# LayerNorm's reciprocal root and the landmark norms by a GpSimd power instruction in place of ScalarE's square root with Newton steps

## The chip, the cores and the metric

The kernel runs on the 8 cores of one Trainium2 chip. The time is the device time of one execution in microseconds, that of the slowest core. Each pair of cores takes one of four sequences of 256 tokens; both cores of a pair compute all 256 tokens through most layers, and each finishes 128 of them. There is no communication between cores.

## The reference

With x of 4 x 256 tokens of width 256, the reference is six residual steps, each on a LayerNorm of x without scale and shift:

```
def _layernorm(x, axis=-1, eps=1e-05):
    m = jnp.mean(x, axis=axis, keepdims=True)
    v = jnp.var(x, axis=axis, keepdims=True)
    return (x - m) / jnp.sqrt(v + eps)

x = x + 0.5 * _L0_ffn_ref(_layernorm(x), ...)     # 16 experts, sigmoid gate, top 4, and a shared expert
x = x + _L0_attn_ref(_layernorm(x), ...)          # causal attention with rotary embedding
x = x + 0.5 * _L0_ffn_ref(_layernorm(x), ...)     # the same experts and weights again
x = x + 0.5 * _L1_ffn_ref(_layernorm(x), ...)     # linear layer with 8 low-rank experts, top 2
x = x + _L1_attn_ref(_layernorm(x), ...)          # local attention, and landmark tokens for all
x = x + 0.5 * _L1_ffn_ref(_layernorm(x), ...)     # the linear layer again
```

The landmark tokens are the third with the highest score:

```
norm = jnp.linalg.norm(x, axis=-1)
mean = jnp.mean(x, axis=1, keepdims=True)
mnorm = jnp.linalg.norm(mean, axis=-1)
div = -jnp.sum(x * mean, axis=-1) / (norm * mnorm + 1e-06)
score = ALPHA * norm + (1.0 - ALPHA) * div
```

## The kernel before

Each core holds its 256 tokens as two tiles of 128 partitions (NT = 2). The five engines each run a program written out by hand, in the order in which the calls stand, and meet through semaphores. The stages are `moe[0]`, `rope`, `moe[1]`, `lora[0]`, `mark`, `lora[1]`, for the six lines of the reference; in the last a core has only its own 128 tokens, so one tile and one column.

Weights of the expert layers come in 25 chunks. ScalarE casts a chunk to bf16 (`w_hi`, inside `split`), GpSimd subtracts that from the chunk to get the low half (`w_lo`, three instructions a chunk, 24 chunks), and VectorE does both for chunk 1. TensorE multiplies high by high, high by low and low by high. The halves are kept in SBUF, and the second expert layer uses them again.

A LayerNorm begins in `ln_vector` on VectorE: statistics (`bn_stats`, `bn_aggr`) of the two tiles, then the reciprocal root, then `xn`. ScalarE computes the square root in `ln_scalar`. VectorE takes its reciprocal y and improves it by one Newton step, y (1.5 - 0.5 v y y), one small instruction for each column and one to combine. `lnt` holds these small columns. TensorE meanwhile runs `keep_warm(15)` (`WARM_LN`; 6 in the last, none in the first stage): products of 512 columns that nothing reads. Behind them in its order are four transposes (line 276), two for each half of the columns, the first and third on tile 0 and the others on tile 1, then another filler product. ScalarE copies one half out of PSUM and VectorE the other, with a high half (`xT_hi`) taken by ScalarE in the expert layers.

ScalarE's functions live in tables, one of which is active; a change of function needs a load. The loads are placed by hand (`preload_act_table`) or ahead of the first instruction that needs another table.

In the landmark stage `mark` VectorE sums the squares of each token (`sqn`), ScalarE takes their root and, from the mean that TensorE leaves in PSUM, the squared norm `sqm` and its root. VectorE in `landmarks` repairs both roots by a Newton step of its own, takes the dots of tokens with the mean (`dot_of`), computes the score `sco` and spreads it (`spread`) for TensorE to transpose; each core ranks all tokens by counting, and the result sets `own_mask`, which the scores of the attention wait for. GpSimd in `mark_pool` subtracts the high halves of keys and values. The query weights of this stage are scaled once, on GpSimd, early.

## Time and profile before

| | us |
|---|---|
| median of 3 runs (210.8 to 212.19) | 211.12 |
| the profiled execution | 211.04 |
| its span, first to last instruction, slowest core (core 3) | 209.2 |
| the spans of the other cores | 207.6 to 208.9 |
| TensorE busy / VectorE / ScalarE / GpSimd on core 3 | 189.5 / 143.5 / 114.9 / 58.6 |

The profile is of one execution, on its slowest core. Its own time is 1.8 us above its span, and within 0.1 of the median. The mean granted clock of TensorE was 0.958 on this core and up to 0.991 on others.

### The profile page before, as it was taken

What the parts mean: (1) busy time and instruction counts of PE and PEld (TensorE: products, weight loads), DVE (VectorE), ACT (ScalarE), POOL (GpSimd) and SP (SyncE); (2) the same over time, 40 slices, a digit from 0 to 9 for tenths busy, and PEclk for the clock granted to TensorE, in tenths of its full rate; (3) what the DMA queues carried; (4) which work ended last, traced back from release to release, by engine and by line L of the source; (5) the groups of instructions that cost most, each with busy time, mean ns of one, the idle gap of its engine ahead of it and who ended that gap; (6) DMA issues with size and microseconds to landing.
All of it is one profiled execution on the core that took longest, in us unless ns stands there. A gap on an engine that the chain in (4) does not pass through costs nothing.

```text
span 209.2 us, 4306 instructions; the slowest of 8 cores (207.6 to 209.2 us)
## 1 busy us (share of the span) xinstructions
PE 189.5 (91%) x1612; PEld 143.3 (68%) x1612; DVE 143.5 (69%) x403; ACT 114.9 (55%) x254; POOL 58.6 (28%) x87
## 2 busy tenths in 40 slices
PE   7399799999999999897999999999999999797864
PEld 2178688888876454576559888888876747356542
DVE  3479969576677497998277755545567569888552
ACT  2576939667435258898346342332346235779540
POOL 0479999999950005000000000000000001610000
PEclk9758999999999999999699999999999999999988
DMA  4999986699000000000000000000000000000000
GB/s 91 287 295 338 334 216 177 181 291 297 21 0 3 0 2 0 3 0 3 0 2 3 0 3 0 3 2 3 0 0 0 3 0 0 2 3 0 5 0 25
DMA packets 4773, 13.55 MB, mean 65 GB/s; under 512 B 656, under 2 KB 1296, under 8 KB 4624
## 3 DMA queue, kind: packets, MB, share of 16 engines
q1 hardware_dynamic: 4752, 13.27, 21.6%
q8 instruction: 13, 0.21, 0.4%
q14 instruction: 8, 0.07, 0.1%
HBM read 13.14 MB, written 0.13 MB: 63 GB/s over the span
## 4 chain that ended last, share of the span: by engine, by line
PE 65%; DVE 16%; ACT 8%; POOL 3%; issue 3%; DMA 3%; SPq 1%; DVEq 0%; ACTq 0%
PE pp L473 30%; PE pp L508 14%; PE pp L267 6%; POOL w_lo L1256 3%; DVE scratch L632 3%; DVE nmax L626 3%; DMA scratch<-in_wall 3%; PE pp L1208 2%; ACT scratch L675 2%; PE pp L787 2%; ACT scratch L666 2%; PE pp L905 2%; PE pp L276 1%; PE pp L732 1%; PE pp L468 1%
## 5 line engine op out<-in xcount | busy, mean ns | idle before, releaser
L473 PE MATMUL pp<-xT_hi,w_hi 128*128 128x256 bf16 x200 | 55.2, 280 | 3.1 <-ACT xT_hi L422 1.7
L473 PE MATMUL pp<-xT_hi,w_lo 128*128 128x256 bf16 x200 | 55.1, 279 | 0.0
L473 PE MATMUL pp<-xT_lo,w_hi 128*128 128x256 bf16 x200 | 54.7, 279 | 0.0
L1256 POOL TENSOR_TENSOR w_lo<-scratch,w_hi 128x256 bf16<-128x256 f32 x72 | 50.1, 733 | 9.5 <-ACT w_hi L1267 9.5
L431 ACT ACTIVATE silu<-pp 128x256 f32<-128x256 f32 x50 | 19.0, 381 | 35.9 <-PE pp L473 35.9
L322 DVE TENSOR_TENSOR QKT<-silu,pp 128x256 f32<-128x256 f32 x44 | 18.4, 419 | 22.2 <-ACT silu L431 22.0
L508 PE MATMUL pp<-w_hi,ghi 128*128 128x256 bf16 x100 | 27.2, 272 | 0.8 <-DVE glo L334 0.8
L508 PE MATMUL pp<-w_hi,glo 128*128 128x256 bf16 x100 | 27.2, 272 | 0.0
L508 PE MATMUL pp<-w_lo,ghi 128*128 128x256 bf16 x100 | 27.2, 272 | 0.0
L334 DVE TENSOR_TENSOR glo<-g,ghi 128x256 bf16<-128x256 f32 x50 | 26.4, 528 | 0.4
L1131 POOL MEMSET V<- 128x16 bf16 x1 | 0.2, 168 | 92.1 <-DVE xTf L284 92.1
L440 ACT ACTIVATE ghi<-g 128x256 bf16<-128x256 f32 x50 | 20.5, 411 | 9.3 <-DVE g L327 7.0
L473 PEld LDWEIGHTS pp<-xT_hi,w_hi 128*128 128x128 bf16 x200 | 19.6, 100 | 7.5 <-ACT xT_hi L422 3.2
L267 PE MATMUL pp<-w_hi 128*128 128x512 bf16 x96 | 23.5, 379 | 0.0
L473 PEld LDWEIGHTS pp<-xT_hi,w_lo 128*128 128x128 bf16 x200 | 20.1, 100 | 2.8
L473 PEld LDWEIGHTS pp<-xT_lo,w_hi 128*128 128x128 bf16 x200 | 20.1, 101 | 2.6
L327 DVE TENSOR_TENSOR g<-QKT,pp 128x256 f32<-128x256 f32 x44 | 18.2, 413 | 4.6 <-PE pp L522 4.6
L1267 ACT ACTIVATE w_hi<-scratch 128x768 bf16<-128x768 f32 x24 | 20.0, 836 | 1.7 <-DMA scratch<-in_wall 1.7
L666 ACT ACTIVATE scratch<-pp,nmax 128x256 f32<-128x256 f32 (+1 forms) x48 | 17.5, 493 | 2.9 <-DVE nmax L626 2.9
L267 PEld LDWEIGHTS pp<-w_hi 128*128 128x128 bf16 x96 | 9.2, 98 | 8.8
L626 DVE TENSOR_REDUCE nmax<-pp 128x4 f32<-128x1024 f32 (+1 forms) x12 | 12.4, 1039 | 2.9 <-PE pp L732 2.9
L745 PE MATMUL pp<-cf,scratch 128*128 128x128 f32 x80 | 12.0, 278 | 1.6 <-DVE scratch L632 1.5
(182 smaller groups left out, 306.6 us busy)
## 6 DMA issues: line engine op xcount, KB each, us to landing
scratch<-in_wall SPq DMA_DIRECT2D x25, 384.0 KB, 7.2
wm<-in_wmisc SPq DMA_DIRECT2D x1, 2312.0 KB, 14.8
cf<-in_const_f SPq DMA_DIRECT2D x1, 353.0 KB, 6.4
x<-in_x SPq DMA_DIRECT2D x2, 128.0 KB, 2.2
cb<-in_const_bf SPq DMA_DIRECT2D x1, 224.0 KB, 6.5
...
```

The source lines that it names most:

```text
L267: nc.tensor.matmul(ps, src[:, 0:P], src[:, P:P + 512], start=True, stop=True)
L322: nc.vector.tensor_tensor(u_s[n % (2 * SLOTS)], silu_s[n % SLOTS], h3(n), ALU.mult).then_inc(S["h_free"], 1)
L327: nc.vector.tensor_tensor(g_s[n % SLOTS], u_s[n % (2 * SLOTS)], psC, ALU.mult).then_inc(S["g"], 1)
L334: nc.vector.tensor_tensor(glo_s[s], g_s[n % SLOTS], ghi_s[s], ALU.subtract).then_inc(S["glo"], 1)
L431: nc.scalar.activation(silu_s[n % SLOTS], h1(n), ACT.Silu).then_inc(S["silu"], 1)
L440: nc.scalar.activation(ghi_s[n % G_SLOTS], g_s[n % SLOTS], ACT.Copy).then_inc(S["ghi"], 1)
L473: return nc.tensor.matmul((h1(c), h3(c))[m], w[:, at], xs[:, k * SEQ:(k + 1) * SEQ], start=first, stop=last, skip_group_check=(c == 0))
L508: mm = nc.tensor.matmul(psY[q], tile(g[s], q, P), w[:, at], start=(c == 0 and n == 0), stop=(c == CH - 1 and n == 2))
L626: nc.vector.tensor_reduce(m, src.rearrange("p a (c k) -> p a c k", c=2), axis=AX, op=ALU.max, negate=True).then_inc(S["nmax"], 1)
L666: e = nc.scalar.activation(Pr[q][:, (2 * a + c) * nk:(2 * a + c + 1) * nk], psS[q][:, a * 512 + c * nk:a * 512 + (c + 1) * nk], ACT.Exp, b ...
L1256: nc.gpsimd.tensor_tensor(w_lo[:, at], tile(w_stage[c % STAGES], m), w_hi[:, at], ALU.subtract).then_inc(w_lo_done, 1)
L1267: nc.scalar.activation(w_hi[:, c * CW:(c + 1) * CW], w_stage[c % STAGES], ACT.Copy).then_inc(w_hi_done, 1)
```

## The change

The root moves from ScalarE to GpSimd, as one instruction `pow` that raises the variance plus eps to -0.5, column by column; the exponents are constants. VectorE adds eps ahead of it, and its reciprocal and Newton steps go. The two roots of the landmark stage are GpSimd's `pow` with 0.5, and their Newton steps go; the score's constants lose the factors that made up for the missing halves. ScalarE loses the square roots and with them the table loads around them: the first table loaded is the sigmoid's, and the exponential's is loaded once for the last three stages. The scaling of the query weights is written in `rope_pool` instead of `mark_pool`. `WARM_LN` and all other counts of filler products stay.

```diff
@@ -231,22 +231,10 @@
                 link.free(nc.vector.bn_stats(tile(stats, q, 6), tile(src, q)))
             link.wait()
             for q in range(n):
-                aggr = nc.vector.bn_aggr(tile(mv, q, 2), tile(stats, q, 6))
-                if q < n - 1:
-                    link.free(aggr)
-            aggr.then_inc(ln_var, 1)
+                link.free(nc.vector.bn_aggr(tile(mv, q, 2), tile(stats, q, 6)))
             link.wait()
-            dve.wait_ge(ln_var, S.place + 1)
-
-            at = slice(0, n)
-            link(nc.vector.tensor_scalar(half_ve[:, at], variances(n), EPS, -0.5, ALU.add, ALU.mult))
+            nc.vector.tensor_scalar(var_eps[:, 0:n], variances(n), EPS, None, ALU.add).then_inc(ln_var, 1)
             dve.wait_ge(ln_root, S.place + 1)
-            link(nc.vector.reciprocal(ry[:, at], root[:, at]))
-            for q in range(n):
-                c = slice(q, q + 1)
-                link.free(nc.vector.scalar_tensor_tensor(rt[:, c], ry[:, c], ry[:, c], half_ve[:, c], ALU.mult, ALU.mult))
-            link.wait()
-            link(nc.vector.scalar_tensor_tensor(rstd[:, at], rt[:, at], 1.5, ry[:, at], ALU.add, ALU.mult))
             for q in range(n):
                 nc.vector.tensor_scalar(tile(xn, q), tile(src, q), mv[:, 2 * q:2 * q + 1], rstd[:, q:q + 1],
                                         ALU.subtract, ALU.mult).then_inc(S["xn"], 1)
@@ -255,9 +243,10 @@
 
             return lambda k: dve.wait_ge(S["x_new"], k + 1)
 
-        def ln_scalar(act, S, n=NT):
-            act.wait_ge(ln_var, S.place + 1)
-            nc.scalar.activation(root[:, 0:n], variances(n), ACT.Sqrt, bias=c_("eps")).then_inc(ln_root, 1)
+        def ln_pool(pool, S, n=NT):
+
+            pool.wait_ge(ln_var, S.place + 1)
+            nc.gpsimd.tensor_tensor(rstd[:, 0:n], var_eps[:, 0:n], c_("minus_half")[:, 0:n], ALU.pow).then_inc(ln_root, 1)
 
         def keep_warm(products, ps=bank[0], src=w_hi):
 
@@ -412,9 +401,8 @@
 
         def moe_scalar(act, S, split):
 
-            ln_scalar(act, S)
+            nc.scalar.preload_act_table(ACT.Sigmoid)
             split(range(0, 1))
-            nc.scalar.preload_act_table(ACT.Sigmoid)
             for k in range(KT):
                 act.wait_ge(S["tp"], k + 1)
                 if k:
...
@@ -933,11 +920,15 @@
             core_tensor(pe, S, rope_core, lambda j: cb_("causal"), w_("proj0"), lead)
 
         def rope_pool(pool, S):
+            ln_pool(pool, S)
             nc.gpsimd.memset(V.rearrange("p (n c) -> p n c", c=VW)[:, :, HD:HD + 1], 1.0).then_inc(S["v_one"], 1)
 
             pool.wait_ge(S["k_hi"], NT)
             val, hi, lo = rope_key(1)
             nc.gpsimd.tensor_tensor(lo, val, hi, ALU.subtract).then_inc(S["k_lo"], 1)
+            pool.wait_ge(ld_wm, 16)
+            wq = w_("qkv1").rearrange("p (k n) -> p k n", k=KT)[:, :, 0:D]
+            nc.gpsimd.tensor_scalar(wq, wq, HD ** -0.5, None, ALU.mult).then_inc(wq_scaled, 1)
 
 
         mark_psT = bank[6], bank[7]
@@ -983,12 +974,7 @@
         def landmarks(dve, S):
 
 
-            a, b_, sco, more, ties, newton = tcol[4:10]
-            newton_m = newton[:, 0:1]
-            dve.wait_ge(S["roots"], 1)
-            link(nc.vector.reciprocal(newton, norm_))
-            link(nc.vector.tensor_tensor(newton, newton, sqn, ALU.mult))
-            link(nc.vector.tensor_tensor(norm_, newton, norm_, ALU.add))
+            a, b_, sco, more, ties = tcol[4:9]
 
             def dot_of(q):
                 link.free(nc.vector.scalar_tensor_tensor(junk[2 + q], tile(xn, q), 1.0, psMean, ALU.mult, ALU.mult,
@@ -996,16 +982,12 @@
 
             dve.wait_ge(S["sqm"], 1)
             dot_of(0)
+            dot_of(1)
             dve.wait_ge(S["roots"], 2)
-            link.free(nc.vector.reciprocal(newton_m, mnorm))
-            dot_of(1)
-            link.wait()
-            link(nc.vector.tensor_tensor(newton_m, newton_m, sqm, ALU.mult))
-            link(nc.vector.tensor_tensor(mnorm, newton_m, mnorm, ALU.add))
-            link(nc.vector.tensor_scalar(a, norm_, mnorm, 4 * SEQ * 1e-6, ALU.mult, ALU.add))
+            link(nc.vector.tensor_scalar(a, norm_, mnorm, SEQ * 1e-6, ALU.mult, ALU.add))
             link(nc.vector.reciprocal(a, a))
-            link(nc.vector.scalar_tensor_tensor(b_, dot, -4 * (1.0 - ALPHA), a, ALU.mult, ALU.mult))
-            link(nc.vector.scalar_tensor_tensor(sco, norm_, ALPHA / 2, b_, ALU.mult, ALU.add))
+            link(nc.vector.scalar_tensor_tensor(b_, dot, -(1.0 - ALPHA), a, ALU.mult, ALU.mult))
+            link(nc.vector.scalar_tensor_tensor(sco, norm_, ALPHA, b_, ALU.mult, ALU.add))
 
             spread = [P, NT, P]
             wide = lambda c: c.rearrange("p (t c) -> p t c", c=P)
@@ -1036,14 +1018,9 @@
             nc.vector.tensor_tensor(own_mask[:, 0:P], far, cb_("own_mask")[:, 0:P], ALU.add).then_inc(S["mask"], 1)
 
         def mark_scalar(act, S):
-            ln_scalar(act, S)
             take_xT(act_copy, act, S, mark_psT, 0)
-            act.wait_ge(S["sq"], NT)
-            nc.scalar.activation(norm_, sqn, ACT.Sqrt).then_inc(S["roots"], 1)
             act.wait_ge(S["mean"], 1)
             nc.scalar.activation(rot[0][:, 0:D], psMean, ACT.Square, accum_out=sqm).then_inc(S["sqm"], 1)
-            act.wait_ge(S["sqm"], 1)
-            nc.scalar.activation(mnorm, sqm, ACT.Sqrt).then_inc(S["roots"], 1)
             def key_high(q):
                 act.wait_ge(S["kv"], q + 1)
                 nc.scalar.activation(tile(kvf, q), psKV[q], ACT.Copy).then_inc(S["kvf"], 1)
...
@@ -1124,9 +1100,11 @@
             core_tensor(pe, S, mark_core, mask_of, w_("proj1"), lead)
 
         def mark_pool(pool, S):
-            pool.wait_ge(ld_wm, 16)
-            wq = w_("qkv1").rearrange("p (k n) -> p k n", k=KT)[:, :, 0:D]
-            nc.gpsimd.tensor_scalar(wq, wq, HD ** -0.5, None, ALU.mult).then_inc(S["wq"], 1)
+            ln_pool(pool, S)
+            pool.wait_ge(S["sq"], NT)
+            nc.gpsimd.tensor_tensor(norm_, sqn, c_("half"), ALU.pow).then_inc(S["roots"], 1)
+            pool.wait_ge(S["sqm"], 1)
+            nc.gpsimd.tensor_tensor(mnorm, sqm, c_("half")[:, 0:1], ALU.pow).then_inc(S["roots"], 1)
             pool.wait_ge(S["xtf"], KT)
             nc.gpsimd.memset(V[:, 0:NT * KVH * VW].rearrange("p (n c) -> p n c", c=VW)[:, :, HD:HD + 1], 1.0).then_inc(S["v_one"], 1)
             for q in range(NT):
...
@@ -1249,6 +1225,8 @@
 
         @block.gpsimd
         def _(pool):
+            pool.wait_ge(ld_ident, 16)
+            ln_pool(pool, moe[0])
             for n, c in enumerate(c for c in range(CH) if c != BY_VECTOR):
                 pool.wait_ge(w_hi_done, n + 1)
                 for m in range(3):
@@ -1256,7 +1234,10 @@
                     nc.gpsimd.tensor_tensor(w_lo[:, at], tile(w_stage[c % STAGES], m), w_hi[:, at],
                                             ALU.subtract).then_inc(w_lo_done, 1)
             rope_pool(pool, rope)
+            ln_pool(pool, moe[1])
+            ln_pool(pool, lora[0])
             mark_pool(pool, mark)
+            ln_pool(pool, lora[1], 1)
 
         @block.scalar
         def _(act):
@@ -1266,11 +1247,10 @@
                         act.wait_ge(ld_w[c % STAGES], 16 * (c // STAGES + 1))
                         nc.scalar.activation(w_hi[:, c * CW:(c + 1) * CW], w_stage[c % STAGES], ACT.Copy).then_inc(w_hi_done, 1)
 
-            nc.scalar.preload_act_table(ACT.Sqrt)
-            act.wait_ge(ld_ident, 16)
             moe_scalar(act, moe[0], split)
             rope_scalar(act, rope)
             moe_scalar(act, moe[1], lambda chunks: None)
+            nc.scalar.preload_act_table(ACT.Exp)
             lora_scalar(act, lora[0], NT)
             mark_scalar(act, mark)
             lora_scalar(act, lora[1], 1)
@@ -1324,7 +1304,8 @@
     p, j = np.arange(P)[:, None], np.arange(P)[None]
     put(f, CF, "ident", np.eye(P))
     put(f, CF, "ones", np.ones(P))
-    put(f, CF, "eps", [EPS])
+    put(f, CF, "minus_half", [-0.5] * NT)
+    put(f, CF, "half", [0.5] * NT)
     for name, n in (("lt4", NGRP), ("lt8", LE)):
         put(f, CF, name, np.arange(n)[None] < np.arange(n)[:, None])
     before = j < p
```

VectorE at the second LayerNorm (`rope`), before; `lnt` are the small columns of the root, `mv` mean and variance:

```order
L234 BN_AGGR mv<-stats 128x2 [waits dve_steps]
L234 BN_AGGR mv<-stats 128x2
L242 TENSOR_SCALAR lnt<-mv 128x2 [waits ln_var,dve_steps]
L244 RECIPROCAL lnt<-lnt 128x2 [waits ln_root,dve_steps]
L247 SCALAR_TENSOR_TENSOR lnt<-lnt 128x1 [waits dve_steps]
L247 SCALAR_TENSOR_TENSOR lnt<-lnt 128x1
L249 SCALAR_TENSOR_TENSOR lnt<-lnt 128x2 [waits dve_steps]
L251 TENSOR_SCALAR xn<-x,mv,lnt 128x256 [waits dve_steps]
L251 TENSOR_SCALAR xn<-x,mv,lnt 128x256
```

and now:

```order
L234 BN_AGGR mv<-stats 128x2 [waits dve_steps]
L234 BN_AGGR mv<-stats 128x2
L236 TENSOR_SCALAR lnt<-mv 128x2 [waits dve_steps]
L239 TENSOR_SCALAR xn<-x,mv,lnt 128x256 [waits ln_root]
L239 TENSOR_SCALAR xn<-x,mv,lnt 128x256
```

The four instructions between line 242 and line 251 go; the wait for the root (`ln_root`) moves to the normalising instruction.

VectorE in the landmark stage between the own columns of the input (`xT_own`) and the copy that spreads the score, before (`tsm` are the columns of norms and scores):

```order
L989 RECIPROCAL tsm<-tsm 128x2 [waits mark_roots]
L990 TENSOR_TENSOR tsm<-tsm 128x2 [waits dve_steps]
L991 TENSOR_TENSOR tsm<-tsm 128x2 [waits dve_steps]
L994 SCALAR_TENSOR_TENSOR junk,tsm<-xn,pp 128x256 [waits mark_sqm,dve_steps]
L1000 RECIPROCAL tsm<-tsm 128x1 [waits mark_roots]
L994 SCALAR_TENSOR_TENSOR junk,tsm<-xn,pp 128x256
L1003 TENSOR_TENSOR tsm<-tsm 128x1 [waits dve_steps]
L1004 TENSOR_TENSOR tsm<-tsm 128x1 [waits dve_steps]
L1005 TENSOR_SCALAR tsm<-tsm 128x2 [waits dve_steps]
L1006 RECIPROCAL tsm<-tsm 128x2 [waits dve_steps]
L1007 SCALAR_TENSOR_TENSOR tsm<-tsm 128x2 [waits dve_steps]
L1008 SCALAR_TENSOR_TENSOR tsm<-tsm 128x2 [waits dve_steps]
```

and now:

```order
L980 SCALAR_TENSOR_TENSOR junk,tsm<-xn,pp 128x256 [waits mark_sqm]
L980 SCALAR_TENSOR_TENSOR junk,tsm<-xn,pp 128x256
L987 TENSOR_SCALAR tsm<-tsm 128x2 [waits mark_roots]
L988 RECIPROCAL tsm<-tsm 128x2 [waits dve_steps]
L989 SCALAR_TENSOR_TENSOR tsm<-tsm 128x2 [waits dve_steps]
L990 SCALAR_TENSOR_TENSOR tsm<-tsm 128x2 [waits dve_steps]
```

The three instructions ahead of the dots and the three around and behind the second dot are gone; the score waits for the second root only.

GpSimd behind the last low half of the weights, before:

```order
L1256 TENSOR_TENSOR w_lo<-scratch,w_hi 128x256 x2
L936 MEMSET V 128x32
L940 TENSOR_TENSOR AK<-scratch,AK 128x16x32 [waits rope_k_hi]
L1129 TENSOR_SCALAR wm<-wm 128x2x256 [waits ld_wm]
L1131 MEMSET V 128x16 [waits mark_xtf]
L1135 TENSOR_TENSOR AK<-kvf,AK 128x8x32 [waits mark_k_hi] x2
```

and now (line 249 is the LayerNorm's power, 1105 and 1107 are the landmark roots):

```order
L1234 TENSOR_TENSOR w_lo<-scratch,w_hi 128x256 x2
L249 TENSOR_TENSOR lnt<-lnt,cf 128x2 [waits ln_var]
L924 MEMSET V 128x32
L928 TENSOR_TENSOR AK<-scratch,AK 128x16x32 [waits rope_k_hi]
L931 TENSOR_SCALAR wm<-wm 128x2x256 [waits ld_wm]
L249 TENSOR_TENSOR lnt<-lnt,cf 128x2 [waits ln_var] x3
L1105 TENSOR_TENSOR tsm<-tsm,cf 128x2 [waits mark_sq]
L1107 TENSOR_TENSOR tsm<-tsm,cf 128x1 [waits mark_sqm]
L1109 MEMSET V 128x16 [waits mark_xtf]
L1113 TENSOR_TENSOR AK<-kvf,AK 128x8x32 [waits mark_k_hi] x2
```

A power stands before the memset of `rope`, three before the landmark stage (third, fourth and fifth LayerNorm), two at its head and one at the end; the first one, not shown, is ahead of all the low halves. The scaling of `wm` has the same neighbours ahead of it as before.

## Rows read from the trace of the kernel before

**Rows 1.** The page: busy time of the engines, and the filler products' group.

```profile
PE 189.5 (91%) x1612; PEld 143.3 (68%) x1612; DVE 143.5 (69%) x403; ACT 114.9 (55%) x254; POOL 58.6 (28%) x87
...
L267 PE MATMUL pp<-w_hi 128*128 128x512 bf16 x96 | 23.5, 379 | 0.0
```

**Rows 2.** The page: the chain that ended last, by line.

```profile
PE pp L473 30%; PE pp L508 14%; PE pp L267 6%; POOL w_lo L1256 3%; DVE scratch L632 3%; DVE nmax L626 3%; DMA scratch<-in_wall 3%; PE pp L1208 2%; ACT scratch L675 2%; PE pp L787 2%; ACT scratch L666 2%; PE pp L905 2%; PE pp L276 1%; PE pp L732 1%; PE pp L468 1%
```

**Rows 3.** Timeline, second LayerNorm: start, duration, engine, line, names, idle before.

```profile
65.94 3.40 PE L267 MATMUL pp<-w_hi 128*128 128x512 bf16 x15
...
67.26 0.25 DVE L234 BATCH_NORM_AGGREGATE mv<-stats 128x2 f32<-128x6 f32 x2
67.54 0.29 ACT L260 ACTIVATE lnt<-mv,cf 128x2 f32<-128x2 f32 x1 [1.64 <-DVE mv L234]
67.61 0.17 DVE L242 TENSOR_SCALAR lnt<-mv 128x2 f32<-128x2 f32 x1
...
67.94 0.17 DVE L244 RECIPROCAL lnt<-lnt 128x2 f32<-128x2 f32 x1 [0.16 <-ACT lnt L260]
...
68.72 0.73 DVE L251 TENSOR_SCALAR xn<-x,mv,lnt 128x256 f32<-128x256 f32 x2
...
69.19 0.14 PEld L276 LDWEIGHTS pp<-cf,xn 128*128 128x128 f32 x1 [0.34 <-DVE xn L251]
...
69.51 0.31 PEld L276 LDWEIGHTS pp<-cf,xn 128*128 128x128 f32 x3 [0.18 <-DVE xn L251]
```

**Rows 4.** Timeline, third LayerNorm: the fillers and the first transpose.

```profile
103.88 3.40 PE L267 MATMUL pp<-w_hi 128*128 128x512 bf16 x15
...
107.12 0.14 PEld L276 LDWEIGHTS pp<-cf,xn 128*128 128x128 f32 x1 [0.34 <-DVE xn L251]
```

**Rows 5.** Timeline, sixth LayerNorm: the fillers, the aggregate, the normalising instruction.

```profile
198.00 1.46 PE L267 MATMUL pp<-w_hi 128*128 128x512 bf16 x6
...
199.20 0.18 DVE L234 BATCH_NORM_AGGREGATE mv<-stats 128x2 f32<-128x6 f32 x1
...
200.46 0.41 DVE L251 TENSOR_SCALAR xn<-x_own,mv,lnt 128x256 f32<-128x256 f32 x1
```

**Rows 6.** Timeline of GpSimd: two subtractions, of 512 and 256 columns.

```profile
79.17 1.16 POOL L940 TENSOR_TENSOR AK<-scratch,AK 128x512 bf16<-128x512 f32 x1 [18.96 <-ACT AK L878]
...
176.69 0.67 POOL L1135 TENSOR_TENSOR AK<-kvf,AK 128x256 bf16<-128x256 f32 x1 [2.20 <-ACT AK L1052]
```

**Rows 7.** Timeline, landmark stage: ScalarE's square, VectorE's columns.

```profile
175.20 0.19 ACT L1044 ACTIVATION_READ_ACCUMULATOR scratch<-pp 128x1 f32 x1
...
176.54 0.16 DVE L1003 TENSOR_TENSOR tsm<-tsm 128x1 f32<-128x1 f32 x1
176.73 0.65 DVE L1004 TENSOR_TENSOR tsm<-tsm 128x1 f32<-128x1 f32 x1
177.41 0.23 DVE L1005 TENSOR_SCALAR tsm<-tsm 128x2 f32<-128x2 f32 x1
...
178.27 0.29 DVE L1012 COPY spread<-tsm 128x256 f32<-128x256 f32 x1
```

**Rows 8.** Timelines, first expert layer: ScalarE, VectorE, GpSimd, and TensorE's last chunk.

```profile
5.47 0.29 ACT L260 ACTIVATE lnt<-mv,cf 128x2 f32<-128x2 f32 x1 [3.47 <-DMA cf<-in_const_f]
...
7.42 0.84 ACT L1267 ACTIVATE w_hi<-scratch 128x768 bf16<-128x768 f32 x1 [1.65 <-DMA scratch<-in_wall]
...
8.28 1.28 ACT L417 ACT_TABLE_LOAD   x1
...
10.48 0.38 ACT L422 ACTIVATE xT_hi<-pp 128x256 bf16<-128x256 f32 x1 [0.52 <-DVE xTf L308]
...
9.46 0.59 DVE L1284 CAST w_hi<-scratch 128x768 bf16<-128x768 f32 x1 [2.08 <-DMA scratch<-in_wall]
...
18.50 41.54 POOL L1256 TENSOR_TENSOR w_lo<-scratch,w_hi 128x256 bf16<-128x256 f32 x60 [0.51 <-ACT w_hi L1267]
...
59.46 0.28 PE L473 MATMUL pp<-xT_hi,w_hi 128*128 128x256 bf16 x1
```

16 lines of the change are left out of this document (6 added, 10 removed).

## The prediction

> **What bounds the kernel now.** I read four views, in this order. First the busy times [rows 1]: TensorE is busy 91% of the span, so a step on another engine matters only where TensorE waits for it or where its filler products end. Then the chain that ended last [rows 2]: 6% of it is line 267, the products that do nothing but keep TensorE occupied across a LayerNorm. Then the timeline around a LayerNorm [rows 3 to 5], and last the two ends of the first expert layer and the landmark stage [rows 7, 8]. The question at each of the six LayerNorms is whether the small VectorE and ScalarE steps or the filler products end last.
>
> In the second LayerNorm [rows 3] the last aggregate ends at 67.26 + 0.25 = 67.51 and the first normalising instruction starts at 68.72: 1.21 us for ScalarE's root, the reciprocal and three Newton steps. The 15 filler products start at 65.94. Their 3.40 us include one whole duration (0.379 on average [rows 1]) and 14 steps, so a step is (3.40 - 0.38) / 14 = 0.216, and they keep the array until 65.94 + 15 x 0.216 = 69.18. The first transpose starts at 69.19, just 0.06 after its input (68.72 + 0.41). So **TensorE's filler and the LayerNorm end together, within 0.06 us**. The other three transposes start at 69.51, behind the second normalising instruction. The third LayerNorm repeats this to 0.01 us [rows 4] (3.24 us from the first filler to the first transpose, against 3.25), and the fourth and fifth do too, so there are four of this kind. Only the sixth differs [rows 5]: six filler products from 198.00 end near 199.3, and the input arrives at 200.46 + 0.41; TensorE idles, so the VectorE path is exposed there in full.
>
> **The LayerNorms.** The change removes from the path the root on ScalarE, the reciprocal, the two small Newton steps and the combining one. It leaves the aggregate, one tensor_scalar (0.17, its row is line 242 [rows 3]) and adds one GpSimd instruction of time P on two columns. Hops between engines are 0.11 (the root ends at 67.54 + 0.29 = 67.83, the reciprocal starts at 67.94). New path: 0.10 + 0.17 + 0.11 + P + 0.11 = 0.49 + P against 1.21, so **the input comes 0.72 - P earlier**.
>
> P isn't in the trace; no GpSimd row computes a power. From below: line 940 takes 1.16 us for 512 columns and line 1135 0.67 for 256 [rows 6], which is 1.9 ns a column and 0.18 fixed, so a plain operation on two columns is 0.18. From above: a power is at least a logarithm, a product and an exponential in software; if each column costs as much as a whole 256-column subtraction does beyond its fixed part, 0.49, P is 0.18 + 2 x 0.49 = 1.2. I take **P = 0.5** (0.4 for one column), below the middle, since both measured rows are vectorised and so near the lower end; the range keeps 0.18 to 1.2.
>
> With P = 0.5 the input is 0.22 earlier. At the second to fifth LayerNorm the filler, which the change leaves at 15, now ends last: the first transpose can't move from 69.18, but the other three, whose loads take 0.31 together, no longer wait for the second tile and follow 0.10 later, at 69.28 instead of 69.51. The most that any P can give there is thus 0.23, and P = 0.5 gives 0.22. Four times: **-0.9**. Upwards there is no such limit: each 0.1 of P beyond 0.72 costs the whole 0.1. At the sixth, with one column, 200.46 - (199.20 + 0.18) = 1.08 becomes 0.47 + 0.4: **-0.21**.
>
> The first LayerNorm gives nothing on this core. Behind its second normalising instruction VectorE waited 2.08 us for the transfer of its own weight chunk, whose cast starts at 9.46 [rows 8], and the copies of the transposed input stand behind the cast.
>
> **The table loads.** By the order of its instructions ScalarE loses eight of its 14 loads of 1.28 us. Those at the LayerNorms ran while it had nothing else, so they are worth nothing. Two could count. In the first expert layer the load at 8.28 held the first high half until 9.56; but the second high half at 10.48 waited for VectorE's copy, which waited for the cast and so for the transfer [rows 8]. Products of the second half follow it, so on this core the gain is at most 0.1; I take 0. The load in the landmark stage is dealt with below.
>
> **GpSimd's queue.** The first power stands ahead of the 72 subtractions. It needs the constants, which let ScalarE's root start at 5.47, and ends near 6.0; the first subtraction needs the high half of the first chunk (7.42 + 0.84), so some 2.3 us cover it. That cover matters: the subtraction stream ends at 18.50 + 41.54 = 60.04, and TensorE's last upward chunk starts at 59.46 right behind the piece it needs [rows 8]. Anything that delays the stream delays the layer. The other powers stand in an empty queue: what is left behind them is a memset and a subtraction of the keys 10 us later, and in the landmark stage the subtraction of line 1135, which starts at 176.69 at the earliest. The scaling of the query weights stays where it ran, as it was next in the queue before too.
>
> **The landmark stage.** Before, VectorE repaired both norms: three instructions on the path before the dots (these go) and a reciprocal and two products after [rows 7]. ScalarE delivers the squared norm of the mean at 175.20 + 0.19 = 175.39. In the changed kernel the dots run from 175.45 to 176.35, and GpSimd's root of the mean ends at 175.39 + 0.11 + 0.4 = 175.9, covered. The score's first step, at 177.41 before, can start at 176.4: 1.0 earlier. But line 1004, a product of two SBUF columns, took 0.65 us instead of the 0.16 of line 1003 just before it, and ended at 177.38, together with GpSimd's subtraction (176.69 + 0.67 = 177.36) [rows 6, 7]. The changed kernel runs its third step, also with two SBUF inputs, into the same subtraction: it starts at 176.8 and will end near 177.4, the last at 177.6, and the copy of line 1012 starts at 177.65 instead of 178.27. Without that wait the gain would be 1.0; with it **-0.6**, and I take it. The Trainium skill (SBUF — State Buffer, section "Who interferes with whom") says the same of this pair of instructions: a VectorE instruction with two SBUF inputs contends with a GpSimd instruction that reads SBUF. By that rule the stall stays, and row 1004 agrees. Behind the copy the keys' low half (178.41 on GpSimd before) and the filler follow closely, and ScalarE's copies have lost the table load that stood in their way, so what comes next can move by 0.6 as well.
>
> **Sum.** 4 x 0.22 + 0.21 + 0.6 = 1.7. The profiled run took 211.04 (span 209.2), the median is 211.12; on both the change is 0.8%: **209.4 us**. In general the change is 5 P - 4.2 for P above 0.5 (one column at P - 0.1).
>
> **Rivals.**
> Slow power. P is 1.3 or more, a routine that works lane by lane. Place: all LayerNorms but the first, where nothing on VectorE can go on. Price: at 1.5, 5 x 1.5 - 4.2 = +3.3, so 214.4. It is slower than before from P = 0.84 and slower by over 1% from 1.26. For it: no row excludes it. Against it: the measured slope of 1.9 ns. Chance 0.15.
>
> Code for the power fetched on first use. If fetching takes over 2.3 us, the subtraction stream and with it the first expert layer start late by the rest. The nearest row is ScalarE's table load, 1.28, which would be covered; four such would cost 2.8 and give 212.2. The Trainium skill (GPSIMD Engine Reference, section 2.1) gives some 6 us for the first call to a freshly loaded kernel; by that estimate the result would be near 213. No row of this trace shows such a load, since both kernels use the same kind of instruction. Chance 0.06.
>
> Early part gains too. Where a core's ScalarE was held by the table load at 8.28 and not by a transfer, the products start earlier, the silu and then the fifth chunk's cast, and the 0.5 us in which GpSimd waited before 18.50 close. With P near 0.3 the sixth LayerNorm gives 0.4. Sum 0.9 + 0.4 + 0.6 + 0.5 = 2.4: 208.7. Chance 0.2, since the slowest core of this profile was held by the transfer.
>
> Nothing arrives. The filler products hide the LayerNorms wholly and the landmark gain is caught by the next wait on the keys; only the sixth LayerNorm's 0.2 remains: 210.9. Chance 0.12.
>
> **How the numbers follow.** My forecast, 208.9 to 210.3, has 0.47. The range for 8 in 10 takes in the early gain on one side and P up to its bound of 1.2 on the other (5 x 1.2 - 4.2 = +1.8): 208.5 to 212.9. One per cent is 2.1 us, about what a measurement of this kernel can tell from no change. Faster by more than that: most of the early rival and the lower edge of the forecast, 0.27. Slower: the slow power and half of the fetch, 0.17. Within: 0.56.
>
> **What would show it.** The power between ln_var and the normalising instruction with a span near 0.5; the first transposes of the second to fifth LayerNorm still at the end of the 15 filler products, all four now back to back; TensorE's idle before the sixth shorter by 0.2; the third score step stretched next to GpSimd's subtraction; GpSimd's first subtraction still right behind the first cast. I'm wrong if the span of the power is over 0.8, or if the fillers of the second LayerNorm start elsewhere than at 65.94.

## The result and the profile after

On the chip of the first measurement the changed kernel took 208.67 to 209.71 us in four executions against 210.78 to 212.45 of the kernel before: ratio **0.9892, 95% interval 0.9849 to 0.9936**, so 1.1% faster. The ratio is one of means; applied to the median of 211.12 it gives 208.8 us, and the median of the four is 209.3. A second measurement on another chip (below) gave 0.9906 (0.9870 to 0.9942). Executions in which the cores of one die ran slow are left out everywhere. The profiled execution took 209.41 us, its cores 205.6 to 207.6; its slowest core is core 6, where that of the kernel before was core 3.

The page of the changed kernel: busy times, the chain by line, the groups of the power and the fillers.

```profile
PE 188.1 (91%) x1612; PEld 142.1 (68%) x1612; DVE 140.1 (67%) x374; ACT 102.5 (49%) x238; POOL 64.1 (31%) x95
...
PE pp L461 29%; PE pp L496 14%; PE pp L256 7%; POOL w_lo L1234 3%; DMA scratch<-in_wall 3%; ACT scratch L654 2%; ACT scratch L663 2%; PE pp L892 2%; DVE nmax L614 1%; PE pp L265 1%; DVE scratch L620 1%; DVE glo L323 1%; PE pp L775 1%; PE pp L456 1%; PE pp L1201 1%
...
L249 POOL TENSOR_TENSOR lnt<-lnt,cf 128x2 f32<-128x2 f32 (+1 forms) x6 | 4.1, 680 | 116.7 <-DVE lnt L236 112.0
...
L256 PE MATMUL pp<-w_hi 128*128 128x512 bf16 x96 | 24.3, 388 | 0.0
```

TensorE's share is 91% as before [rows 1] and the chain has nearly the same members [rows 2]. 29 VectorE and 16 ScalarE instructions are gone, eight have come to GpSimd. The filler's mean rose from 379 to 388 ns for the same 96 products, a first sign that in this execution more of them ran at a lower clock.

Second LayerNorm, slowest core: timeline, to be held against [rows 3].

```profile
66.68 3.40 PE L256 MATMUL pp<-w_hi 128*128 128x512 bf16 x15
...
68.00 0.25 DVE L234 BATCH_NORM_AGGREGATE mv<-stats 128x2 f32<-128x6 f32 x2
68.28 0.17 DVE L236 TENSOR_SCALAR lnt<-mv 128x2 f32<-128x2 f32 x1
68.53 0.70 POOL L249 TENSOR_TENSOR lnt<-lnt,cf 128x2 f32<-128x2 f32 x1 [8.60 <-DVE lnt L236]
...
69.27 0.74 DVE L239 TENSOR_SCALAR xn<-x,mv,lnt 128x256 f32<-128x256 f32 x2 [0.82 <-POOL lnt L249]
69.73 0.14 PEld L265 LDWEIGHTS pp<-cf,xn 128*128 128x128 f32 x1 [0.15 <-DVE xn L239]
69.91 0.69 PE L265 MATMUL pp<-cf,xn 128*128 128x128 f32 x4
70.06 0.31 PEld L265 LDWEIGHTS pp<-cf,xn 128*128 128x128 f32 x3 [0.18 <-DVE xn L239]
```

The four transposes before, for comparison:

```profile
69.19 0.87 PE L276 MATMUL pp<-cf,xn 128*128 128x128 f32 x4
```

From the aggregates' end (68.25) to the normalising instruction it is 1.02 us instead of 1.21. The first transpose starts 69.91 - 66.68 = 3.23 us behind the first filler, as before (3.25), so the fillers still set it. The four transposes together last 0.69 us instead of 0.87 and end 3.92 us behind the first filler, 4.12 before (69.19 + 0.87 - 65.94). So TensorE gets the input 0.20 earlier, as VectorE's path is 0.19 shorter. The third to fifth LayerNorm read alike. The sixth [rows 5], from the aggregate on:

```profile
198.20 0.18 DVE L234 BATCH_NORM_AGGREGATE mv<-stats 128x2 f32<-128x6 f32 x1
198.42 0.15 DVE L236 TENSOR_SCALAR lnt<-mv 128x1 f32<-128x1 f32 x1
198.65 0.57 POOL L249 TENSOR_TENSOR lnt<-lnt,cf 128x1 f32<-128x1 f32 x1 [17.18 <-DVE lnt L236]
199.26 0.41 DVE L239 TENSOR_SCALAR xn<-x_own,mv,lnt 128x256 f32<-128x256 f32 x1 [0.69 <-POOL lnt L249]
```

It takes 0.88 us there, 1.08 before. Landmark stage, VectorE's score steps and GpSimd beside them [rows 6, 7]:

```profile
174.09 0.42 DVE L980 SCALAR_TENSOR_TENSOR junk<-xn,pp 128x256 f32<-128x256 f32 x1 [0.25 <-ACT scratch L1023]
...
174.44 0.42 DVE L980 SCALAR_TENSOR_TENSOR junk<-xn,pp 128x256 f32<-128x256 f32 x1
...
174.78 0.23 DVE L987 TENSOR_SCALAR tsm<-tsm 128x2 f32<-128x2 f32 x1
...
175.24 0.16 DVE L989 SCALAR_TENSOR_TENSOR tsm<-tsm 128x2 f32<-128x2 f32 x1
175.44 0.61 DVE L990 SCALAR_TENSOR_TENSOR tsm<-tsm 128x2 f32<-128x2 f32 x1
176.08 0.29 DVE L994 COPY spread<-tsm 128x256 f32<-128x256 f32 x1
176.29 0.68 DVE L997 TENSOR_TENSOR AQ<-pp,AQ 128x512 bf16<-128x512 f32 x1
...
176.43 0.44 PE L1072 MATMUL pp<-cf,spread 128*128 128x128 f32 x2
...
174.14 0.55 POOL L1107 TENSOR_TENSOR tsm<-tsm,cf 128x1 f32<-128x1 f32 x1 [0.78 <-ACT scratch L1023]
...
175.36 0.67 POOL L1113 TENSOR_TENSOR AK<-kvf,AK 128x256 bf16<-128x256 f32 x1 [0.56 <-ACT AK L1029]
```

The stall next to GpSimd's subtraction is there, on the fourth step (line 990, 0.61 us). The transposes of the spread score (line 1072) start 0.06 behind the end of its copy. First expert layer [rows 8], GpSimd:

```profile
5.14 0.70 POOL L249 TENSOR_TENSOR lnt<-lnt,cf 128x2 f32<-128x2 f32 x1 [4.71 <-DMA cf<-in_const_f]
8.46 2.24 POOL L1234 TENSOR_TENSOR w_lo<-scratch,w_hi 128x256 bf16<-128x256 f32 x3 [2.61 <-ACT w_hi L1248]
```

The first power is done 2.6 us before the first subtraction can start. And the landmark attention core, core 0, in stretches of 2 us (after the length come the busy times of PE, PEld, DVE, ACT and POOL with their counts, then the granted clock, the DMA engines' share and GB/s). First the kernel before, then the changed kernel:

```profile
192.00:194.00 2.00, 1.41 (x25) 1.10 (x23) 1.48 (x4) 1.83 (x5) 0.00 (x0) 1.00 0.00 0
194.00:196.00 2.00, 1.57 (x49) 1.46 (x46) 1.50 (x3) 0.87 (x2) 0.00 (x0) 1.00 0.07 12
196.00:198.00 2.00, 1.54 (x16) 0.92 (x13) 0.50 (x2) 0.72 (x2) 0.00 (x0) 1.00 0.00 0
```

```profile
190.00:192.00 2.00, 1.70 (x41) 1.60 (x41) 1.76 (x4) 1.15 (x3) 0.00 (x0) 1.00 0.03 8
192.00:194.00 2.00, 1.75 (x15) 1.00 (x15) 0.68 (x3) 0.00 (x0) 0.00 (x0) 0.52 0.00 0
194.00:196.00 2.00, 1.64 (x4) 0.95 (x5) 0.31 (x1) 0.28 (x1) 0.00 (x0) 0.50 0.00 0
196.00:198.00 2.00, 2.00 (x6) 0.45 (x3) 1.21 (x5) 0.00 (x0) 0.57 (x1) 0.50 0.00 0
198.00:200.00 2.00, 1.94 (x11) 1.22 (x11) 0.51 (x3) 0.28 (x1) 0.00 (x0) 0.77 0.00 0
```

The clock falls to 0.50 (1.2 GHz) where TensorE transposes y, projects and runs the fillers of the sixth LayerNorm. TensorE had been thinly busy for some 6 us before that (1.45, 1.52 and 1.70 of 2 us each from 186 on). But it was as thinly busy on this core in the kernel before (1.41, 1.57 and 1.54 in the rows above), and there the clock stayed at 1.00: a thin stretch doesn't decide it alone. Put together from the starts of the first statistics and the first normalising instruction of each LayerNorm, the landmark instructions (own mask is the end of its last write) and the last VectorE end, as means of the eight cores of each profiled execution:

```
us, mean of 8 cores              before   after   gain
LN 1 statistics -> LN 2            63.65   63.26   0.39
statistics -> input, LN 2..5        8.95    8.17   0.78
statistics -> input, LN 6           1.72    1.52   0.20
input 2 -> LN 3 (rope attention)   34.90   34.73   0.17
input 5 -> spread copy              5.81    4.95   0.86
spread copy -> own mask             3.72    3.79  -0.07
own mask -> LN 6                   16.92   17.50  -0.58
input 6 -> end                      6.33    6.31   0.02
```

The table leaves out two stages of constant length between the LayerNorms 3 to 5, and what lies ahead of the first. Terms two, three and five are the same on every core to 0.03 us. The others scatter from core to core: own mask to LN 6 is 16.75 us on six of eight cores before (17.27 and 17.59 on two), but on one of eight after (17.4 to 17.9 on seven); the rope stage is 34.4 or 35.7 us in either kernel.

### The profile page after: what moved, and what is told of

Its sections match the earlier page's. It is cut to its first block, busy times and chain, and to the rows that moved or that the text cites. A ratio compares the mean times of both kernels' runs of the same rounds, so it can differ in the third digit from the quotient of the medians.

```text
span 207.6 us, 4256 instructions; the slowest of 8 cores (205.6 to 207.6 us)
## 1 busy us (share of the span) xinstructions
PE 188.1 (91%) x1612; PEld 142.1 (68%) x1612; DVE 140.1 (67%) x374; ACT 102.5 (49%) x238; POOL 64.1 (31%) x95
## 4 chain that ended last, share of the span: by engine, by line
PE 62%; issue 11%; DVE 10%; ACT 7%; POOL 5%; DMA 3%; SPq 1%; POOLq 0%; DVEq 0%; ACTq 0%
PE pp L461 29%; PE pp L496 14%; PE pp L256 7%; POOL w_lo L1234 3%; DMA scratch<-in_wall 3%; ACT scratch L654 2%; ACT scratch L663 2%; PE pp L892 2%; DVE nmax L614 1%; PE pp L265 1%; DVE scratch L620 1%; DVE glo L323 1%; PE pp L775 1%; PE pp L456 1%; PE pp L1201 1%
## 5 line engine op out<-in xcount | busy, mean ns | idle before, releaser
L249 POOL TENSOR_TENSOR lnt<-lnt,cf 128x2 f32<-128x2 f32 (+1 forms) x6 | 4.1, 680 | 116.7 <-DVE lnt L236 112.0
L419 ACT ACTIVATE silu<-pp 128x256 f32<-128x256 f32 x50 | 19.0, 382 | 35.9 <-PE pp L461 35.7
L256 PE MATMUL pp<-w_hi 128*128 128x512 bf16 x96 | 24.3, 388 | 0.0
```

Source lines behind the costliest of these rows:

```text
L256: nc.tensor.matmul(ps, src[:, 0:P], src[:, P:P + 512], start=True, stop=True)
L419: nc.scalar.activation(silu_s[n % SLOTS], h1(n), ACT.Silu).then_inc(S["silu"], 1)
```

## The experiments

All ran on all eight cores beside the kernel before. A median of the slowest core alone separates 1 us badly, because it takes the worst of eight draws of the clock. So I also give the mean span of the eight cores, averaged over the executions, as a difference to the kernel before on the same chip, with its standard error. The runs are from three chips (`ln_only`, `mark_only`, `pow_twice` and `hold` from one, `after_again`, `late_klo`, `table_late` and `hold_both` from a second, the others from a third), so a comparison of two runs of different chips goes through the kernel before. "Falls" are cores of the profiled execution whose own mask to LN 6 is over 16.9 us.

**The halves of the change.** `ln_only` puts back, in the changed kernel, both ScalarE roots and the Newton steps of the landmark norms, with the table loads around them:

```diff
-            nc.gpsimd.tensor_tensor(norm_, sqn, c_("half"), ALU.pow).then_inc(S["roots"], 1)
-            nc.gpsimd.tensor_tensor(mnorm, sqm, c_("half")[:, 0:1], ALU.pow).then_inc(S["roots"], 1)
+            nc.scalar.activation(norm_, sqn, ACT.Sqrt).then_inc(S["roots"], 1)
+            nc.scalar.activation(mnorm, sqm, ACT.Sqrt).then_inc(S["roots"], 1)
```

> The changed kernel, but the landmark norms are taken as in the kernel before (two ScalarE square roots, Newton steps and the factors 4 on VectorE). Read from the two traces, the change is a sum: 0.19 us in each of the second to fifth LayerNorms, 0.21 in the sixth, some 0.3 in the first expert layer, 0.8 in the landmark stage between the normalised input and the spread copy, and -0.85 in the landmark attention core, where TensorE's granted clock falls from 1.00 to 0.50 on seven of eight cores (two of eight before). Theory: here the 0.8 goes, the other gains stay: 0.97 + 0.3 = 1.3 us under the kernel before, about 209.8 us. On the clock two accounts part. If the shorter landmark stage brings the fall, the stretch from the own mask to the sixth LayerNorm is 16.75 us on most cores again. If the fall has to do with what the LayerNorms did earlier, it stays at 17.4 to 17.9 on most cores, and the time is about 210.6 us. Rival: the landmark stage gave nothing that reaches the end, then this kernel is as fast as the changed one, 208.8 us.

Measured: 0.9960 (0.9932 to 0.9989), 210.85 us; mean span -0.94 +- 0.11; input to spread copy 5.80; falls on 4 of 8 cores.

`mark_only` does that exchange the other way round in the kernel before.

> The kernel before with one part of the change: the landmark norms by the two GpSimd powers, no Newton steps there, the scaling of the query weights still ahead of them on GpSimd; every LayerNorm by ScalarE's square root as before. Theory: normalised input to spread copy 5.8 us becomes 4.95 to 5.0 (0.8 us less), with the last score step at 0.6 us beside GpSimd's subtraction instead of 0.17. If that shortening brings the fall of the clock in the attention core, own mask to sixth LayerNorm is 17.4 to 17.9 us on most cores and the kernel ends at the time before, 211.1 us; if not, it ends at 210.3 us. Rival, that the LayerNorms carry the whole gain: 211.1 us and a landmark stage of the same length.

Measured: 0.9982 (0.9955 to 1.0009), 211.33 us; mean span -0.75 +- 0.09; input to spread copy 4.95; falls on 4 of 8. Each half gives what its stage says, the LayerNorms 0.94 (0.98 by the stages) and the landmark stage 0.75 (0.79). Both profiled executions have four falls, between the two of before and the seven of after, and yet both halves keep the whole gain of their stage; the falls of one execution don't show in the mean of twelve. The rival that only one half counts is out.

**The changed kernel again**, beside the three after it.

> The changed kernel as it is, beside the three that follow, so that they have it on the same chip. Over the kernel before: the five LayerNorms 0.97 us and the landmark stage 0.79 are measured singly (mean span of a core 0.94 and 0.75 us shorter in the two halves), minus what the clock's fall in the landmark attention core costs, 0.85 us on a core where it falls. Theory: mean span of a core about 1.9 us shorter, 208.9 to 209.3 us, the clock's fall in the attention core on more than half of the cores. Rival: the fall on seven of eight cores was the draw of one execution, then it is on two or three of eight as in the kernel before, and the mean span is 2.0 us shorter or more.

Measured: 0.9906 (0.9870 to 0.9942), 208.90 us; mean span -2.00 +- 0.16; falls on 7 of 8 again. The halves add up to -1.69 +- 0.14, the whole within the errors. The falls came out as the theory had them and the mean span as the rival had it. The terms that are the same on every core add up to 0.78 + 0.20 + 0.86 - 0.07 = 1.77 without any fall, and the gain is no smaller than that. The account of the clock, further below, comes back to this.

**The power twice.** In LayerNorms 2 to 6:

```diff
+            if S.place:
+                nc.gpsimd.tensor_tensor(lnt[:, 2 * NT:2 * NT + n], var_eps[:, 0:n], c_("minus_half")[:, 0:n], ALU.pow)
```

> The changed kernel with the suspected cost doubled: in the second to sixth LayerNorm GpSimd does its power twice, the first time into columns that nothing reads. Theory (each power lies wholly on the path, since VectorE's normalising waits for it and TensorE's fifteen fillers end before it): aggregate to normalised input grows by the 0.70 us of a power of two columns in four LayerNorms and by 0.56 in the sixth, 3.4 us in all: 208.8 + 3.4 = 212.2 us. Rival: GpSimd overlaps two such instructions in a row, or the fillers still cover part of it: 1.7 us or less, at most 210.5 us. Second rival: TensorE's longer idle time lowers its clock behind a LayerNorm: over 3.4, to 214 us.

Measured: 1.0055 (1.0032 to 1.0077), 212.73 us; mean span +1.12 +- 0.07. Second LayerNorm, core 0:

```profile
67.23 0.70 POOL L250 TENSOR_TENSOR lnt<-lnt,cf 128x2 f32<-128x2 f32 x1 [8.08 <-DVE lnt L236]
67.89 0.69 POOL L251 TENSOR_TENSOR lnt<-lnt,cf 128x2 f32<-128x2 f32 x1
...
68.61 0.74 DVE L239 TENSOR_SCALAR xn<-x,mv,lnt 128x256 f32<-128x256 f32 x2 [1.47 <-POOL lnt L251]
```

Statistics to input grow by 0.65 in four LayerNorms and by 0.52 in the sixth: 3.12 us, as the difference of the mean spans (1.12 + 2.00 = 3.12; that it fits to the digit is luck, as the two are from different chips and uncertain by 0.17 together). The second power starts 0.66 behind the first, so 0.04 overlap. The theory holds but for that: a power on this path costs 0.65 of its 0.70 us, and both rivals (1.7 us or less, over 3.4) are out. An estimate of the break-even follows: 3.12 us for 0.69 more of power is 4.5 us per us, so the gain of 2.0 is gone at a power of 0.70 + 2.0 / 4.5 = 1.14 us. It is an upper estimate, since this run leaves the landmark stage's powers single: there the root of the mean ended at 174.14 + 0.55 = 174.69, 0.09 ahead of the first score step, so a slower power would soon cost there too.

**What a power costs**, measured by itself where GpSimd is idle (five added powers and a product).

> The changed kernel with five more GpSimd powers, of 1, 2, 4, 16 and 64 columns, and a product of one column, where GpSimd has nothing to do (behind the third LayerNorm). The changed kernel shows 0.70 us for two columns and 0.56 for one. Theory: 0.42 us of fixed cost and 0.14 a column: 0.56, 0.70, 0.98, 2.7 and 9.4 us. Rival: vectorised behind a fixed cost, 64 columns under 2 us. The time stays the changed kernel's, since nothing waits for them.

```profile
L1239 POOL TENSOR_TENSOR lnt<-cf 128x64 f32<-128x64 f32 x1 | 10.5, 10517 | 0.0
L1239 POOL TENSOR_TENSOR lnt<-cf 128x16 f32<-128x16 f32 x1 | 2.9, 2891 | 0.0
L1239 POOL TENSOR_TENSOR lnt<-cf 128x4 f32<-128x4 f32 x1 | 1.0, 1002 | 0.0
L1239 POOL TENSOR_TENSOR lnt<-cf 128x2 f32<-128x2 f32 x1 | 0.8, 833 | 0.0
...
L1239 POOL TENSOR_TENSOR lnt<-cf 128x1 f32<-128x1 f32 x1 | 0.6, 562 | 0.0
L1240 POOL TENSOR_TENSOR lnt<-cf 128x1 f32<-128x1 f32 x1 | 0.2, 192 | 0.0
```

Measured (one execution, 209.94 us). From 16 to 64 columns it is (10517 - 2891) / 48 = 159 ns a column, and some 0.35 fixed; two columns of ones took 0.83, the LayerNorms' two 0.70, and a plain product of one column takes 0.19. The rival (64 columns under 2 us) is out: each further column costs its full price. The change pays only because it needs one or two columns.

**The stall in the landmark stage.** GpSimd waits for the spread copy before the keys' low half:

```diff
+            pool.wait_ge(S["spread"], 1)
             for q in range(NT):
                 pool.wait_ge(S["k_hi"], q + 1)
```

> The changed kernel with GpSimd's subtraction of the first key tile's low part held back until VectorE has copied the score. In the changed kernel the last of four score steps on VectorE takes 0.61 us beside that subtraction (0.16 us for the step before it, of the same size). Theory: it is the contention of the two engines; now the step takes 0.16 to 0.17 us, normalised input to spread copy falls from 4.95 to 4.50 us, and as the key's low part still comes before TensorE's fillers end the kernel gains 0.4 us. Rival: the subtraction now collides with VectorE's low part of the queries (0.68 us) and with the comparison behind it, and the 0.45 comes back between spread copy and own mask (3.79 us becomes 4.2): no change in the time.

Measured: 0.9935 (0.9910 to 0.9961), 209.78 us; mean span -1.90 +- 0.12, the changed kernel's; input to spread copy 4.50, spread copy to own mask 4.25. Core 0:

```profile
173.46 1.03 PE L1059 MATMUL pp<-wm,xTf 128*128 128x256 f32 x4
...
173.79 0.16 DVE L990 SCALAR_TENSOR_TENSOR tsm<-tsm 128x2 f32<-128x2 f32 x1
173.98 0.29 DVE L994 COPY spread<-tsm 128x256 f32<-128x256 f32 x1
174.29 0.69 DVE L997 TENSOR_TENSOR AQ<-pp,AQ 128x512 bf16<-128x512 f32 x1
174.33 0.59 PE L256 MATMUL pp<-w_hi 128*128 128x512 bf16 x2
174.36 0.68 POOL L1114 TENSOR_TENSOR AK<-kvf,AK 128x256 bf16<-128x256 f32 x1 [1.20 <-DVE spread L994]
...
174.76 0.38 PE L1072 MATMUL pp<-cf,spread 128*128 128x128 f32 x2
```

The stall is gone (0.16), so it was the neighbour. By the Trainium skill (SBUF — State Buffer, "Who interferes with whom") a VectorE instruction with two SBUF inputs contends with GpSimd's reads; the run agrees for line 990, and the query subtraction of line 997, which reads PSUM and SBUF, isn't stretched beside GpSimd (0.69 here, 0.68 in the changed kernel with GpSimd idle). Yet nothing reaches the end, as the rival said but not by its reason: the copy is ready at 173.98 + 0.29 = 174.27, and TensorE transposes it only at 174.76, behind the second key product and two fillers. The wait has moved to TensorE's queue. Without those two fillers some 0.4 us should be there (an estimate, 174.76 - 174.33); that wasn't tried.

**Without the small number:**

> The changed kernel without the small number added to the variances (VectorE's step of 0.17 us and the hop around it are left out; the output differs by that). Theory: aggregate to normalised input is 0.20 to 0.25 us shorter in every LayerNorm; but TensorE's fifteen fillers end 0.15 us before the transposes start, so in the second to fifth LayerNorm the start of the transposes moves by 0.15 us at most, and what lies behind (normalised input to next LayerNorm) grows by 0.05 to 0.1; in the sixth, with six fillers, all of it counts. Rival: the fillers don't bound it, all intervals behind keep their length.

Measured (one execution, 209.18 us): statistics to input 0.09 to 0.10 shorter in all five (not 0.20 to 0.25), and up to 0.03 of it lost behind the second to fifth, nothing behind the sixth. In the second LayerNorm of core 0 the power starts 0.08 behind the aggregates' end:

```profile
66.84 0.25 DVE L234 BATCH_NORM_AGGREGATE mv<-stats 128x2 f32<-128x6 f32 x2
...
68.01 0.73 DVE L242 TENSOR_SCALAR xn<-x,mv,lnt 128x256 f32<-128x256 f32 x2 [0.92 <-POOL lnt L252]
...
67.17 0.70 POOL L252 TENSOR_TENSOR lnt<-mv,cf 128x2 f32<-128x2 f32 x1 [7.77 <-DVE mv L234]
```

A power that follows the aggregate directly is followed by a longer gap to the normalising instruction (67.87 to 68.01, 0.14 against 0.04), which here waits for two semaphores. Whether that is the reason wasn't tried; the step of 0.17 and its hop of 0.08 were worth 0.10 in all.

**The clock.** `hold` adds six fillers in three gaps of TensorE in the landmark attention core, two at each `hold()`:

```diff
                 for k, m in C.pt_banks(j):
+                    if k and j >= 2:
+                        hold()
                     if m >= 3:
                         pe.wait_ge(S["PT_lo"], m - 2)
...
                 for k, m in C.pt_banks(j):
+                    if k and j == len(C.units) - 1:
+                        hold()
                     pe.wait_ge(S["PT_lo"], m + 1)
```

> The changed kernel with six more filler products of 512 columns in the landmark attention core, two in each of three idle gaps of TensorE (0.55, 0.58 and 0.43 us long), where it waits for VectorE's low parts of the transposed probabilities. Two fillers take 0.44 us at full clock, so they should cost nothing by themselves. Theory: TensorE's clock falls at 192 to 194 us because the stretch ahead of it is thin (1.45 to 1.75 us busy of each 2 us); with the fillers the granted clock stays at 1.00 on more cores, own mask to sixth LayerNorm goes from 17.4 to 17.9 back to about 16.75 us, and the kernel gains up to 0.85 us: 208.0 us. Rival: the clock falls all the same, and the fillers, at half the speed, delay the products behind them by up to 0.4 us: 209.2 us.

Measured: 0.9866 (0.9831 to 0.9900), 208.96 us; mean span -2.52 +- 0.12; own mask to LN 6 16.75 us on all eight cores. The stage is as the theory had it, the time isn't (208.0 expected). Core 0:

```profile
190.00:192.00 2.00, 1.84 (x33) 1.32 (x32) 1.93 (x4) 1.40 (x3) 0.00 (x0) 1.00 0.00 0
192.00:194.00 2.00, 1.85 (x30) 1.05 (x29) 1.19 (x3) 0.42 (x2) 0.00 (x0) 1.00 0.03 8
194.00:196.00 2.00, 1.62 (x7) 0.93 (x8) 0.45 (x2) 0.28 (x1) 0.00 (x0) 1.00 0.00 0
```

`hold_both` adds three in the rope core, one ahead of the last but one weighing, two ahead of the last.

> The changed kernel with the six filler products in the landmark attention core, and three more in the rope attention core: one ahead of the last but one weighing of values, two ahead of the last (idle gaps of 0.23 and 0.61 us). In the profiled executions so far the stretch from the second LayerNorm's normalised input to the third LayerNorm is 34.40 us on some cores and 35.75 on others (two of eight in the changed kernel, three of eight in the kernel before), with the granted clock at 0.50 around 100 us on the long ones. Theory: the same cause as in the landmark core, a thin stretch of TensorE ahead of the fall (1.4 to 1.6 us busy of 2 us at 96 to 100 us); with the fillers all cores are at 34.4, and since the slowest of eight cores is nearly always one that drew the long stretch, the kernel gains about 1.2 us on the one with the landmark fillers alone: 207.5 us. Rival: three fillers don't reach, the long stretch stays on two or three cores, 208.8 us.

Measured: 0.9883 (0.9855 to 0.9912), 208.72 us; mean span -2.15 +- 0.10. The rope stage is 34.83 us on all eight cores: no fall, 0.43 of fillers on the path, and the time is 1.2 us above the 207.5 expected. So I moved them one weighing forward:

```diff
+                    if C is rope_core and j in (5, 6):
+                        hold(j - 4, bank[3])
```

> The changed kernel with the six fillers in the landmark attention core as before, and the three in the rope core moved. In the run with both, the two last of those three stood ahead of a weighing that TensorE did not wait for, and the stretch was 34.83 us on all eight cores: no clock fall, but 0.43 us of fillers on the path. Here one stands in the idle gap of 0.24 us and two in the gap of 0.52 us ahead of it. Theory: 34.4 us on all eight cores with a clock of 1.00, and own mask to sixth LayerNorm 16.75 us on all; mean span of a core 0.4 us below that run, 2.5 us below the kernel before; 208.2 us. Rival: placed there they are too early, and the clock falls again on a few cores (35.7 us): 208.9 us.

Measured: 0.9865 (0.9833 to 0.9897), 208.59 us; mean span -2.52 +- 0.05; rope stage 34.37 to 34.42 and own mask to LN 6 16.75 on all eight. The theory holds for both stages and the mean span; the time is 0.4 us above the 208.2 expected. The mean span is that of `hold`, so the rope fillers show no gain of their own. Against the changed kernel (-2.00 +- 0.16 on another chip) the mean span is 0.5 shorter; on the slowest core alone the two ratios overlap, and the gain of the fillers isn't shown. Over all profiled executions: without fillers in the landmark core 48 falls on 80 cores, with them none on 32; in the rope core 13 on 88, and none on 24. The falls aren't all gone: on two of the eight cores of `hold_moved` the clock drops to 0.50 behind the sixth LayerNorm instead, and input 6 to the end takes 6.88 us there and 6.22 on the other cores. `hold` has two such cores as well.

**The table load in the first expert layer.**

```diff
-            nc.scalar.preload_act_table(ACT.Sigmoid)
             split(range(0, 1))
+            nc.scalar.preload_act_table(ACT.Sigmoid)
```

> The changed kernel with ScalarE's load of the sigmoid table back where the kernel before has it, behind the first cast of the weights (1.28 us) and ahead of the high part of the input. In one profiled execution the changed kernel reached its second LayerNorm 0.4 us earlier on average than the kernel before; in those of the half with the LayerNorms alone 0.2 us later, though its first expert layer is the same code. Theory: the start of GpSimd's unbroken row of 54 to 60 subtractions (17.7 to 19.3 us) goes with the arrival of the weights, which differs from one execution to the next, and the table load costs nothing: no change against the changed kernel. Rival: the earlier load lets the input's high part, and with it the second cast and the stage behind it, come earlier: 0.3 to 0.5 us slower than the changed kernel.

Measured: 0.9920 (0.9892 to 0.9948), 209.44 us; mean span -1.89 +- 0.11, LN 1 to LN 2 64.10 us, falls on 2 of 8. The stage spoke for the rival and the span for no change. So the same edit on the held clock:

> The kernel of the run beside it (clock held in both attention cores), with the sigmoid table load back behind the first cast. With the clock's falls gone the difference of the two is the price of the table load alone. Theory from the stage tables (first to second LayerNorm 63.5 us on average in six profiled executions with the early load, 64.1 with the late one): 0.5 us slower than the run beside it. Rival, which the prediction held (the first expert layer gains nothing, GpSimd's subtractions follow the arrival of the weights): same within 0.15 us.

Measured: 0.9873 (0.9846 to 0.9901), 208.91 us; mean span -2.52 +- 0.10, exactly that of `hold_moved`, and 63.54 us from LN 1 to LN 2 in both. The early load is worth nothing, to 0.1 us; my stage averages had been the scatter of the weights' arrival (with the early load single cores lie between 62.7 and 64.5).

## Why the prediction came out where it did

The forecast was 209.4, the measurement 208.8 by the ratio and 209.3 by the median, faster by about one per cent. The sum of 1.7 us is near the mean gain (2.0 +- 0.2) and nearer to the stages' 1.77, but three terms were mis-sized, and that the total fits is in part luck.

**The power, P = 0.5.** It is 0.70 for two columns and 0.56 for one. The bounds of 0.18 and 1.2 held it; "near the lower end" because "both measured rows are vectorised" was the wrong reason, for `pow_sizes` shows the column at 159 ns against the 1.9 ns of a subtraction.

**The hops, 0.10 + 0.11 + 0.11.** They are 0.03 + 0.08 + 0.04. I had taken the hop of ScalarE's root to VectorE [rows 3] for both hops with GpSimd. The two errors cancel: 0.32 + 0.17 + 0.5 = 0.99 forecast, 1.02 measured. So the gain of 0.19 instead of 0.22 per LayerNorm and 0.20 instead of 0.21 in the sixth is right only as a sum, and "5 P - 4.2" is not: at the measured P = 0.70 it gives a gain of 0.7, and the rest of the 1.77 is five times the 0.17 of the hops and 0.19 in the landmark stage. At P = 1.39 (`pow_twice`) it gives +2.8 and the chip +1.1. The slow power would have made the kernel slower from about 1.1 us on, not from 0.84.

**The fillers' limit.** The first transpose stayed at the end of the 15 fillers (3.23 us) and the other three moved up, as forecast. The limit of 0.23 is a little soft: `no_eps` brought the total to about 0.27.

**The landmark stage, -0.6.** It is -0.79: the copy came 0.86 earlier, where the forecast had 0.62, and 0.07 went behind it. The rival "nothing arrives" falls with `mark_only`. The mis-sized part is the two dots, from the start of the first to the first score step: 174.78 - 174.09 = 0.69, where I had 176.4 - 175.45 = 0.95. GpSimd's root of the mean was covered, as forecast, but by 0.09 and not by 0.45. The stall came, but on the fourth step, because GpSimd's subtraction began 0.58 behind the first step (174.78 and 175.36), where I had 0.3. "It would be 1.0 without" fails: `late_klo` removes the stall and gains nothing, since TensorE's key product and fillers end at the same point. The next wait stood right behind the stall, and I hadn't looked for it.

**The first LayerNorm and the first expert layer, 0.** `hold_table_late` bears it out, and "early part gains too" falls. My test, fillers of the second LayerNorm elsewhere than at 65.94, was met (66.68 here, 65.38 on core 0) and would have misled: the second LayerNorm's start differs by 1.5 us between the cores of one execution.

**Fetched code.** Nothing of the kind: the first power takes 0.70 like the others.

**What was missing: the clock.** Nothing in the prediction is about the granted clock. In the profiled executions the changed kernel has its falls on 7 of 8 cores twice, the kernel before on 2 of 8 once, and in that one pair of executions they give back 0.58 of the mean span. That the change draws them isn't shown. The mean clock of every core is known for every execution, and over the cores it is 0.968 to 0.971 over 57 executions of the kernel before on three chips, 0.966 over eight of the changed kernel and 0.969 over the four of the first measurement, of which the profiled one has the lowest, 0.964. On the chip that ran both the difference is 0.002, where five more falls on eight cores, of some 7 us at half clock each, would make 0.010. And the mean gain of 2.0 leaves little room for 0.58 given back beside stages of 1.77. So the two falls before may be the lucky draw of one execution, and the falls may cost either kernel about the same. Shown is that thin stretches stand ahead of the falls, though cores with the same thin stretches kept their clock, and that fillers in the gaps end the falls in the stages that they stand in (none on 32 cores, against 48 on 80). Which core falls, and when, stays open.
